# A state-space scan block with an int8 FFN: a fourth gate-up product and the down tiles' scaling on GpSimd, head and tail reordered, other slot tables

**Trace summary.** How to read it: one execution, slowest core, us unless ns; L and a number is a source line. 1 busy time by engine, 2 the same in 40 slices (tenths; PEclk the granted TensorE clock), 3 DMA queues, 4 the chain that set the end, 5 groups by cost and what they waited for, 6 DMA issues and landing times.

```text
span 596.9 us, 10613 instructions
## 1 busy us (share of the span) xinstructions
PE 510.9 (86%) x3535; PEld 381.1 (64%) x3535; DVE 538.4 (90%) x620; ACT 453.6 (76%) x896; POOL 482.6 (81%) x430
## 2 busy tenths in 40 slices
PE   6656689879997999979997999979998889879995
PEld 4444458754786559754786559745786469755872
DVE  3999988799999999999999999999999999998233
ACT  4898967986789948995889948995699648981341
POOL 2898759697999979997999979997999977992140
PEclk9665668999999899999999999999999999989998
DMA  6978212101221112111221012110112101000000
GB/s 207 377 265 314 90 38 88 28 27 36 72 72 54 35 37 77 67 55 36 72 72 63 27 37 72 41 62 22 37 37 72 31 23 37 37 0 1 1 37 36
DMA packets 22921, 41.71 MB, mean 70 GB/s; under 512 B 3265, under 2 KB 7617, under 8 KB 22866
## 3 DMA queue, kind: packets, MB, share of 16 engines
q1 hardware_dynamic: 21776, 40.85, 20.5%
q10 hardware_dynamic: 1090, 0.17, 0.2%
HBM read 36.68 MB, written 4.33 MB: 69 GB/s over the span
## 4 chain that ended last, share of the span: by engine, by line
PE 35%; ACT 33%; issue 14%; DVE 12%; POOL 3%; DMA 2%; SPq 0%; DVEq 0%; ACTq 0%; POOLq 0%
ACT psE L500 14%; PE psF L380 13%; PE psH L368 9%; PE psF L433 5%; DVE acc L820 5%; ACT L500 4%; ACT sg L554 3%; DVE h L806 3%; PE psF L388 2%; ACT sg L561 2%; ACT L561 2%; ACT hp L576 2%; DVE stage L863 2%; PE psF L404 2%; ACT L528 2%
## 5 line engine op out<-in xcount | busy, mean ns | idle before, releaser
L693 POOL TENSOR_TENSOR dBx<-u_chan,Bb 128x1024 f32<-128x1024 f32 x126 | 297.6, 2363 | 8.0 <-DVE h L806 4.1
L806 DVE TENSOR_TENSOR_SCAN h<-psE,dBx 128x1024 f32<-128x1024 f32 x128 | 292.0, 2282 | 9.1 <-issue 5.2
L500 ACT ACTIVATE psE<-dt_chan,A 128x255 f32<-128x255 f32 x512 | 212.1, 466 | 15.5 <-DVE h L806 15.1
L368 PE MATMUL psH<-ident,h 128*128 128x128 f32 x1024 | 155.7, 293 | 41.2 <-DVE acc L820 34.6
L820 DVE SCALAR_TENSOR_TENSOR acc<-psH,C_tok,acc 128x512 f32<-128x512 f32 x240 | 166.8, 735 | 3.5 <-PE psH L368 3.3
L368 PEld LDWEIGHTS psH<-ident,h 128*128 128x128 f32 x1024 | 122.9, 150 | 73.4 <-DVE h L806 45.5
L380 PE MATMUL psF<-xh,wu 128*128 128x256 f16 x448 | 106.0, 281 | 23.7 <-DVE stage L863 15.6
L380 PE MATMUL psF<-xl,wu 128*128 128x256 f16 x448 | 105.7, 280 | 0.0
L433 PE MATMUL psF<-wd,hp 128*128 128x512 f16 x448 | 103.2, 379 | 0.5
L380 PE MATMUL psF<-xh,wg 128*128 128x256 f16 x448 | 100.5, 273 | 2.8 <-ACT sg L554 2.1
L380 PE MATMUL psF<-xl,wg 128*128 128x256 f16 x448 | 100.4, 273 | 0.0
(11 more groups left out here) (106 smaller groups left out, 461.5 us busy)
## 6 DMA issues: line engine op xcount, KB each, us to landing
Bb<-B_rows SPq DMA_DIRECT2D x63, 256.0 KB, 3.2
x_chan<-in_x_chan SPq DMA_DIRECT2D x8, 512.0 KB, 3.9
x_tok<-in_x SPq DMA_DIRECT2D x8, 512.0 KB, 5.3
out_y<-yb SPq DMA_DIRECT2D x16, 256.0 KB, 2.0
stage<-in_wg SPq DMA_DIRECT2D x2, 896.0 KB, 10.0
stage<-in_wu SPq DMA_DIRECT2D x2, 896.0 KB, 9.1
hp<-in_wg SPq DMA_DIRECT2D x2, 896.0 KB, 9.3
hp<-in_wu SPq DMA_DIRECT2D x2, 896.0 KB, 8.5
```

What stands on the lines that cost most here:

```text
L368: last = nc.tensor.transpose(H[c][:, k * P:(k + 1) * P], h[:, j % 4, k, c * P:(c + 1) * P], ident[:])
L500: nc.scalar.activation(E[:, j % 2, k, 1:TU], dt_chan[:, q % 3, k, 1:TU], ACT.Exp, scale=A[:, k, n:n + 1]).then_inc(dA_ready, 1)
L693: nc.gpsimd.tensor_tensor(dBx[:, j % 4], u_chan[:, q % 2], Bb[:, j // 2 % 4, j % 2:j % 2 + 1, :].to_broadcast([P, KC, TU]), ALU.mult).then ...
L806: nc.vector.tensor_tensor_scan(h[:, j % 4].rearrange("p k t -> p (k t)"), E[:, j % 2].rearrange("p k t -> p (k t)"), dBx[:, j % 4].rearran ...
```

**Old kernel.**

- median of 3 runs: 597.19 us (595.59 to 598.36)
- profiled execution: its own time, span: 598.66 us, 596.9 us
- VectorE busy: 538.4 us (90%)
- TensorE busy: 510.9 us (86%)
- GpSimd busy: 482.6 us (81%)
- ScalarE busy: 453.6 us (76%)
- last scan starts: 540.3 us
- mean granted TensorE clock: 0.934

**Computes.**

```
# x: (4, 512, 512); 16 states per channel; FFN 512 -> 1792 -> 512, integer weights with a scale per output row
xp = einsum(x, x_proj_w); dt_in, B, C = split(xp, 16, 16, 16)
dt = softplus(dt_in @ dt_proj_w.T + dt_proj_b)
h  = exp(dt * -exp(A_log)) * h + dt * B * x     # a step of the scan over 512 positions
y  = sum_n(h * C) + D * x
x  = layernorm(x + y)
g, u = x @ (gate_wq * gate_scale).T, x @ (up_wq * up_scale).T
x  = layernorm(x + (silu(g) * u) @ (down_wq * down_scale).T)
```

**Change tried.** Pair 6's gate-up product goes from VectorE to GpSimd in all rounds but the last; ScalarE scales the up tile into hf first. A finished down tile is copied out of PSUM by ScalarE and multiplied with ds_bc by GpSimd, where VectorE did both in one instruction. GpSimd makes dBx of slot 1's turn before the pow of the first layernorm, and copies h_last for two states at a time. At the head there are five warm-up matmuls in the place of eight, other orders of loads and a memset moved forward; D + 1 is computed by GpSimd. In the last round the last down tile is made and finished in two halves of 256 columns. The slot tables of tiles, down products, casts and the second layernorm change. Declarations are left out here.

```diff
@@ -26,19 +26,16 @@
-TILES_AT = {2: (("U", 2), ("U", 3), ("U", 6)), 3: (("U", 7), ("G", 0), ("G", 1)), 4: (("G", 2), ("G", 3), ("G", 4)),
-            5: (("G", 5), ("G", 6), ("G", 7)), 6: (("G", 8), ("G", 9), ("G", 10)), 7: (("G", 11), ("G", 12), ("G", 13)),
-            8: (("U", 10), ("U", 11), ("U", 0)), 9: (("U", 1), ("U", 4), ("U", 5)), 10: (("U", 8), ("U", 9), ("U", 12)),
-            11: (("U", 13),)}
+TILES_AT = {2: (('U', 2), ('U', 3), ('U', 6)), 3: (('U', 7), ('G', 0), ('G', 1)), 4: (('G', 2), ('G', 3), ('G', 4), ('G', 5)), 5: (('G', 6), ('G', 7)), 6: (('G', 8), ('G', 9), ('G', 10)), 7: (('G', 11), ('G', 12), ('G', 13)), 8: (('U', 10), ('U', 11), ('U', 0), ('U', 1), ('U', 4)), 9: (('U', 5), ('U', 12)), 10: (('U', 13), ('U', 8), ('U', 9))}
...
-BY_POOL = (1, 3, 5)
-DOWN_AT = {12: (0, 7), 13: (7, 18), 14: (18, 29), 15: (29, 40), 16: (40, 56)}
+BY_POOL = (1, 3, 5, 6)
+DOWN_AT = {12: (0, 6), 13: (6, 16), 14: (16, 27), 15: (27, 40), 16: (40, 56)}
@@ -47,18 +44,21 @@
 SOFTPLUS_AT[0, 13] = 2
-SOFTPLUS_AT.update({(q - 2, 13): q for q in range(3, NU)})
+SOFTPLUS_AT.update({(q - 2, 15): q for q in range(3, NU)})
...
+DOWN_COPY_AT = {14: 0, 16: 1}
+DOWN_SCALE_AT = {17: 0, 18: 1}
 PLUS_AT = {2: 0, 3: 1}
-LN2_AT = {6: 0, 7: 1}
-RSTD2_AT = {7: 0, 8: 1}
-NORM2_AT = {8: 0, 9: 1}
+LN2_AT = {7: 0, 8: 1}
+RSTD2_AT = {9: 0, 10: 1}
+NORM2_AT = {12: 0, 13: 1}
...
-UP_ORDER = (1, 3, 5, 0, 2, 4, 6)
+UP_ORDER = (1, 3, 5, 0, 2, 6, 4)
 ORDER = (1, 3, 0, 2, 5, 4, 6)
@@ -317,11 +318,12 @@
             sp.dma_start(us_sb[:], us).then_inc(scale_in, 16)
+            sp.wait_ge(xc_in[0], 16)
             sp.dma_start(D1[:], Dw.to_broadcast([P, D])).then_inc(D_in, 16)
             load_tok(0)
+            rows_out(0)
             sp.dma_start(ds_bc[:], dscale.to_broadcast([P, D])).then_inc(dsc_in, 16)
             load_weights(0)
-            rows_out(0)
             for m in range(1, 4):
@@ -330,7 +332,7 @@
             for r, scans, ffn, ends, setup in rounds():
-                for s in range(NS if r <= NU else 13):
+                for s in range(NS):
                     if scans and s % 2 == 0 and r * 8 + s // 2 + 4 < 8 * NU:
@@ -435,8 +437,20 @@
+            def down_last():
+                q = NU - 1
+                ps = fill("down", q, 1)
+                for half, to in ((0, ps[:, 0:D // 2]), (1, E[:, 0, 0, :])):
+                    d0 = half * D // 2
+                    for part in (0, 1):
+                        for t in range(OT):
+                            last = nc.tensor.matmul(to, hp[:, part, t, P:2 * P], wd16[:, t, d0:d0 + D // 2],
+                                                    start=(part == 0 and t == 0), stop=(part == 1 and t == OT - 1))
+                    last.then_inc(down_ps, 1)
             pe.wait_ge(warm_set, 1)
-            for i in range(8):
+            for i in range(5):
                 nc.tensor.matmul(F[1][:, 0:TU], warm[:, 0:P], warm[:], start=True, stop=True)
@@ -466,9 +480,9 @@
                         h_to_tok(j, 1)
-                    if ends and s + NS in DOWN_AT:
+                    if ends and r <= NU and s + NS in DOWN_AT:
                         down(r - 2, *DOWN_AT[s + NS])
-                    if r == NU and s in (0, 2):
+                    if r == NU and s == 2:
                         keep_warm()
@@ -488,8 +502,11 @@
                             tile(kind, r - 1, t)
-                    if ffn and s in DOWN_AT:
+                    if ffn and s in DOWN_AT and r < NU:
                         down(r - 1, *DOWN_AT[s])
+                    if r == NU and s == NS - 1:
+                        down(r - 1, 0, 2 * OT)
+                        down_last()
@@ -575,6 +592,11 @@
+            def copy_down(q, c):
+                act.wait_ge(down_ps, 2 * q + c + 1)
+                wait(act, out_done[2 * (q % 2) + c], 16 * (q // 2))
+                nc.scalar.copy(yb[:, q % 2, c, :], F[bank("down", q, c)][:]).then_inc(ds_done, 1)
             def norm2(q, c):
@@ -585,10 +607,10 @@
-            GATES_AT = {4: (0, 1), 5: (2,), 6: (3,), 7: (5,), 8: (6,)}
-            GATES_FIRST_AT = {7: 4}
-            UPS_AT = {3: 1, 4: 3, 9: 5}
-            CAST_AT = {8: (1,), 9: (3, 0), 10: (2,), 12: (5, 4), 13: (6,)}
+            GATES_AT = {4: (0,), 5: (1, 2), 6: (3,), 7: (5,)}
+            GATES_FIRST_AT = {7: 4, 8: 6}
+            UPS_AT = {3: 1, 4: 3, 9: 5, 12: 6}
+            CAST_AT = {9: (1, 3), 10: (0, 2), 11: (5, 4), 13: (6,)}
             SILUS_AT = {6: 0, 10: 1}
@@ -646,6 +668,10 @@
                         silus(r - 1, SILUS_AT[s])
+                    if ffn and scans and s in DOWN_COPY_AT:
+                        copy_down(r - 1, DOWN_COPY_AT[s])
+                    if ends and r <= NU and s + NS in DOWN_COPY_AT:
+                        copy_down(r - 2, DOWN_COPY_AT[s + NS])
                     if ends and s in NORM2_AT:
@@ -670,7 +696,8 @@
                 wait(pool, carry_set, q)
-                nc.gpsimd.tensor_scalar(h_last[:, :, n], h[:, j % 4, :, TU - 1], 1.0, None, ALU.mult).then_inc(hl_set, 1)
+                nc.gpsimd.tensor_scalar(h_last[:, :, n - 1:n + 1], h[:, j % 4 - 1:j % 4 + 1, :, TU - 1].rearrange("p l k -> p k l"),
+                                        1.0, None, ALU.mult).then_inc(hl_set, 2)
@@ -724,8 +751,13 @@
+            def scale_down(q, c):
+                pool.wait_ge(ds_done, 2 * q + c + 1)
+                pool.wait_ge(scales_set, 1)
+                nc.gpsimd.tensor_tensor(yb[:, q % 2, c, :], yb[:, q % 2, c, :], ds_bc[:], ALU.mult).then_inc(y_mul, 1)
             def plus_x2(q, c):
-                pool.wait_ge(ds_done, 2 * q + c + 1)
+                pool.wait_ge(y_mul, 2 * q + c + 1)
                 nc.gpsimd.tensor_tensor(yb[:, q % 2, c, :], yb[:, q % 2, c, :], acc[:, q % 3, c, :], ALU.add).then_inc(y_set, 1)
@@ -746,35 +778,39 @@
-            PRODUCT_AT = {7: 1, 8: 3, 11: 5}
-            LOW_AT = {9: (1,), 10: (3, 0), 11: (2,), 13: (5, 4), 14: (6,)}
+            PRODUCT_AT = {7: 1, 8: 3, 11: 5, 13: 6}
+            LOW_AT = {10: (1,), 11: (3,), 12: (0, 2), 13: (5, 4, 6)}
...
             pool.wait_ge(nh_set, 1)
+            pool.wait_ge(D_in, 16)
+            nc.gpsimd.tensor_scalar(D1[:], D1[:], 1.0, None, ALU.add).then_inc(D1_set, 1)
             scale_x(0)
...
             for r, scans, ffn, ends, setup in rounds():
-                for s in range(NS if r <= NU else 13):
+                for s in range(NS):
                     j = NS * r + s
-                    if ffn and scans and s == 1:
-                        rstd_1(r - 1)
                     if r == NU and s == 1:
...
                         dBx_of(j + 2)
-                    if 1 <= j <= NS * NU and ((j - 1) // NS) % 2 == 0:
+                    if ffn and scans and s == 1:
+                        rstd_1(r - 1)
+                    if 1 <= j <= NS * NU and ((j - 1) // NS) % 2 == 0 and j % 2 == 0:
                         keep_last(j - 1)
...
                         carries(r, 12, 16)
+                    if ends and r <= NU and s + NS in DOWN_SCALE_AT:
+                        scale_down(r - 2, DOWN_SCALE_AT[s + NS])
                     if ends and r <= NU and s in PLUS_AT:
...
                         rstd_2(r - 2, RSTD2_AT[s])
-                    if setup and s == 4:
+                    if setup and s == 3:
                         scale_x(r + 1)
@@ -783,7 +819,7 @@
                         low_h(r - 1, s - 5)
-                    if setup and s == 5:
+                    if setup and s == 6:
                         u_of(r + 1)
@@ -886,6 +922,26 @@
+            def last_halves():
+                q, c = NU - 1, 1
+                n = 2 * q + c + 1
+                wait(dve, out_done[2 * (q % 2) + c], 16 * (q // 2))
+                for half in (0, 1):
+                    cols = slice(half * D // 2, (half + 1) * D // 2)
+                    dve.wait_ge(down_ps, n + half)
+                    tile = E[:, 0, 0, :] if half else F[bank("down", q, c)][:, cols]
+                    nc.vector.tensor_tensor(yb[:, q % 2, c, cols], tile, ds_bc[:, cols], ALU.mult).then_inc(ds_done, 1)
+                    dve.wait_ge(ds_done, n + half)
+                    nc.vector.tensor_tensor(yb[:, q % 2, c, cols], yb[:, q % 2, c, cols], acc[:, q % 3, c, cols], ALU.add).then_inc(y_set, 1)
+                    dve.wait_ge(y_set, n + half)
+                    nc.vector.bn_stats(st_end[:, half, :], yb[:, q % 2, c, cols]).then_inc(ln2_st, 1)
+                dve.wait_ge(ln2_st, n + 1)
+                nc.vector.bn_aggr(mv2[:, c, :], st_end[:]).then_inc(ln2_mv, 1)
+                dve.wait_ge(ln2_mv, n)
+                wait(dve, out_set, n - 2)
+                nc.vector.tensor_scalar(ve2[:, c:c + 1], mv2[:, c, 1:2], EPS, None, ALU.add)
+                nc.vector.tensor_scalar(nm2[:, c:c + 1], mv2[:, c, 0:1], -1.0, None, ALU.mult).then_inc(ln2_nm, 1)
             def largest_scale():
@@ -912,24 +968,23 @@
-            PAIR_AT = {9: (0,), 10: (2,), 11: (4,), 12: (6,)}
```

(29 more changed lines are left out.)

**After the run.** New time over old: 0.9955, so close to no change.

| | before | after |
|---|---|---|
| median (20 runs each) | 594.12 us | 592.25 us |
| range | 592.64 to 598.36 | 589.58 to 595.94 |
| ratio, 95% interval | | 0.9955 (0.9936 to 0.9975) |
| profiled execution: own time, span | 598.66, 596.9 us | 590.85, 589.1 us |
| busy: VectorE, GpSimd, ScalarE | 538.4, 482.6, 453.6 us | 531.6, 504.3, 466.8 us |

The account below looks back on a forecast made before the run. VectorE was taken to set the pace in the long middle. From 597.2 us, 10 for the rounds, 1.5 for the head and 1 for the tail came off: 584.7, stated as 585.5 us, range 579 to 594.

Parts of the forecast that it names:

- VectorE sets the pace: Middle of the kernel: VectorE works 65.6 of each 66.6 us round; two scalings and one product leave it, 2.3 us per round.
- VectorE's 64.3: Rounds: VectorE's work per round after the change, set against about 64.0 us that GpSimd would need.
- GpSimd takes it over: Rounds: two scalings and one product at 1.27 us each; fits only because dBx of slot 1 fills the pow wait, 26.4 us.
- 1.5 us of the 2.3 are kept: Seven rounds: two engines so nearly full wait for each other, so 1.5 us per round instead of 2.3, 10 us.
- ScalarE has the room: Rounds: ScalarE gets two copies and a product's two scalings, about 2.1 us, and has room for them.
- The head gives 1.5 us: Kernel start: three fewer warm-up matmuls give about 1.3 us, earlier zeroing part of 1.02 us; 1.5 us taken.
- The tail gives 1 us: Kernel end: the halved last chunk shortens the VectorE chain after the last matmul by about 1 us.
- The other side: Rounds: GpSimd becomes the bound, about 67 us in odd rounds, late dBx delay scans; about 601 us; slower given 0.06.

**Why the prediction was wrong.**

The forecast was 585.5 us from 597.2; measured was a gain of 0.45%, about 2.7 us. The direction was right, the gain about four times too large. By the two traces, rounds 2 to 7 gave 3.6 us together where 1.5 each, 9 in all, were forecast. (In round 1 the trace before had the half clock where the one after had the full one, so it can't be compared.) The start up to the end of round 0 lost 3.1 us where 1.5 were to be gained, and the tail gave 0.5 of 1.

The step that failed is that GpSimd's added work would cost VectorE nothing, as a dBx product moved into GpSimd's wait ahead of the pow; 1.5 us were to come off each round, and 0.5 came. The main cause: **VectorE's write of the variance at the end of a round now stands beside that dBx and lasts until it ends, up to 1.57 us instead of 0.17.** With the stall gone rounds 2 and 4 took 65.3 us instead of 66.3 and 66.5, and rounds 2 to 5 on average 65.5 instead of 66.06: more than half of the 1.0 us per round that was missing. From the start of a round's last scan to the start of the third scan of the next, the kernel before takes 15.54 us (ends of rounds 2 to 4), the changed one 16.11, 15.47 and 16.28, though both down scalings of VectorE fell out of it. What was kept is the gate-up product's removal, 0.8 us per round, less the 0.3 by which that stretch grew on average: 66.58 to 66.06 us in rounds 2 to 5 (1.4 us in round 7). Two waits that grew, for TensorE's transposes and for ScalarE's exps, go with the rest. The head's loss is of the same kind in part: there two instructions of VectorE stand beside GpSimd's.

- *VectorE sets the pace, and 2.3 us per round come off it.* The pace was read rightly, the size was not quite: the durations of neighbouring instructions overlap. By starts, a slot with a product takes 4.28 us and one without 3.50, so the product is worth 0.78, not 0.95; the two scalings are worth 0.58 (210.49 to 211.07 us before) and 0.59 (2.79 to 2.20 us in slot 0), not 1.34. That makes about 1.9 us, and with the stall gone VectorE's busy time did fall by it, from 65.6 to 63.7 us of round 3. The forecast's "VectorE's 64.3" is a slip: 65.6 less 2.3 is 63.3.
- *GpSimd takes it over at 1.27 us each, about 3 us per round, and fits because dBx of slot 1 fills the wait ahead of the pow.* The sizes held (1.274 us each). GpSimd went from 60.9 us in odd rounds and 62.4 in even ones, not 61.0 in all, to 64.4 to 64.8, and the wait went from 26.4 to 2.9 us in all. But this is the step that failed: filling that wait puts GpSimd inside a dBx just when VectorE writes the layernorm's variance, a 128x2 tensor_scalar between two SBUF tiles. It then ends only with the dBx: 0.17 us before, 0.63 to 1.57 after from the second on, 5.5 us in seven. Two runs show that this makes the even rounds longer. With the variance and mean written one column at a time, beside the same dBx, the instruction took no longer than before and rounds 2 and 4 fell from 66.34 and 66.52 to 65.34 and 65.35 us; the kernel took 588.5 us. With the pow back ahead of the dBx, GpSimd idle at that moment, the two-column form took 0.168 us and these rounds 65.35 us; the kernel took 589.5 us. The Trainium skill, SBUF — State Buffer, section Who interferes with whom, says that VectorE and GpSimd share a port pair under an exclusive lock, taken by VectorE in a 2-port mode or with two SBUF inputs, and that the one that comes second blocks for the whole instruction; the trace agrees: ve ends at 344.05 us, the dBx at 344.03. The Trainium skill, VectorE: DVE Perf Modes, section Mode 2×_2P, says that this mode wants source and destination in SBUF and an outermost dimension of more than one element that is even (or odd and equal in both); that fits the two columns which stall and the one column which takes 0.154 us every time.
- *1.5 us of the 2.3 are kept, since two engines so full wait for each other.* Kept were 0.5. The discount was made for the wrong reason, and where it came near, with the stall gone (1.2 us kept in even rounds, 0.8 to 1.0 in odd ones), that is luck: with 2.1 us of GpSimd's work per round left out (most of the down tiles' scaling), the rounds did not shorten, and with that and the one-column moments together they were within 0.04 us of the one-column form alone. GpSimd's load shows only in its order: with the pow first, the odd rounds grew from 65.7 to 66.8 us, TensorE waiting 1.5 us for the low parts of h. So the piece that fills the wait costs the even rounds about 1.1 us and saves the odd ones 1.1.
- *ScalarE has the room.* It has (57 of 66 us), yet one of its two copies stands ahead of norm1. Without the stall, the third scan waits 0.84 us (0.54 before) for exps at the end of the row copy, norm1, xh, xh, exps. And TensorE's transposes keep VectorE 0.56 us (0.16 before), behind 13 down products instead of 11. With 11 that wait fell to 0.15 us, but the start of the next round took it back, and the rounds stayed (0.02 us less in four). That the copy itself is what lengthens ScalarE's row is argued from the trace; it was not run.
- *The head gives 1.5 us.* The projection and the table load came 1.4 and 2.2 us earlier, as forecast, and the second scan came 1.6 us later (22.54 against 20.93). The same lock takes it. The second u product, two SBUF inputs, stood 2.64 us beside GpSimd's scaling of x_tok, which started 0.9 us later than before, behind D + 1 (1.51 us on GpSimd, put at nothing in the forecast); and the scaling of us_sb stood 2.31 us (0.22 before) beside a dBx. With the head put back and the paired h_last copies kept, the second scan still started at 22.54 us, with us_sb beside GpSimd's third dBx. In the changed kernel it stands beside the second, as GpSimd's first starts 1.8 us later, when the rows of B land. So both the order of loads and the pairing lead there; which costs how much was not run. The rest of round 0's 3.5 us lies in slots 4 and 5, and it goes with the clock: the five kernels in which the two took 9.0 to 9.4 us had a granted clock of 0.50 to 0.69 from 28 to 33 us, the three in which they took 7.1 to 7.4, the kernel before among them, 0.83 to 1.00. No run changed the clock alone.
- *The tail gives 1 us.* From the end of the last scan to the end it was 54.3 us before and 53.8 after: 0.5.
- *The other side, GpSimd as the bound at 601 us,* did not come: its 64.4 to 64.8 us stayed inside the round.

The range, 579 to 594, holds the time, but that owes something to luck: the three runs that it started from had a median of 597.2 us, all twenty 594.1.

**What to carry to other kernels.**

Before filling an engine's idle time, see what its neighbour does in it: GpSimd's wait was the moment at which VectorE's small write between two SBUF tiles was free to run. Look in the trace for one form with two durations; here the trace of before already had a 128x512 tensor_scalar of VectorE at 0.43 us (D + 1) and at 1.82 us (ds_bc, beside dBx). And take what an instruction is worth from the distance of starts in slots with and without it, and ask of each saving whether another engine's chain ends in the same slot. Before laying a longer slot to an edit, compare the granted clock in it: the kernel with most of the down tiles' scaling left out had rounds 1.3 us longer just where the half clock had fallen on them.

**What the runs showed of the hardware.**

- A tensor_scalar of 2 columns between SBUF tiles took up to 1.57 us beside a GpSimd tensor_tensor and ended with it; written as two of one column it took 0.21 us for both, in the same place.
- Some tenths of a microsecond decide which of the two waits. In three kernels with the changed head the second u product started at 10.34 to 10.50 us and GpSimd's scaling of x_tok at 10.33 to 10.71; the two products together took 1.48 us and the scaling 2.68 to 2.90. In the three others the scaling started at 10.38 to 10.45 us and the second product at 10.86 to 11.18; the two products took 3.44. The first scan started at 13.6 to 13.8 us or at 15.9 to 16.2.
- The half clock on round 1's gate-up matmuls made that round longer by 3.8 us: 69.08 us with it (clock 0.57 from 82 to 98 us) in the kernel with one-column moments and the old down slots, 65.26 without (0.89) in the one-column kernel. Where it fell on part of the gate-up matmuls of slots 2 and 3 (clock 0.76 over 7 us instead of 1.00), the rounds were 1.3 us longer.
